# One prologue around the typed tables, all edge scores beside the mixing, and wider spacing of stages in the typed layers

### Which function is being tuned?

```python
h = jnp.maximum(_layernorm(x), 0.0)
# typed layer, twice
k, q, v = (typed_linear(h, ntype, W).reshape(n, H, DH) for W in (Wk, Wq, Wv))
kw = edge_typed(k[src], etype, W_att)
mv = edge_typed(v[src], etype, W_msg)
a = (kw * q[dst]).sum(-1) * pri.T[etype] / np.sqrt(DH)
att = softmax_by_segment(a, dst)
agg = jax.ops.segment_sum(att[:, :, None] * mv, dst, num_segments=n)
ho = typed_linear(agg, ntype, Wa) * sk + h * (1.0 - sk)
h = layer_norm(h + ho, ln_g[l], ln_b[l]); outs.append(h)
# mix, then the plain attention
x = x + layer_norm(sum(w[i] * outs[i]), agg_g, agg_b)
h = jnp.maximum(_layernorm(x), 0.0)
scores = einsum(q1[src], k1[dst]) / np.sqrt(HD) + (edge_attr_128 @ Wc + bc)
probs = softmax_by_segment(scores, dst)
out = h + zeros.at[src].add(probs * v1[dst]) @ Wo + bo
x = x + out + relu(_layernorm(out) @ W1 + b1) @ W2 + b2
```

### What does the change do?

The six stages ahead of the first typed layer become one stage, `prologue`. Its spine is the loop over 25 blocks that makes the first layer's tables, now unrolled; the small work of the other stages (order check, window masks, gates, indices) is given to single turns of the loop as `side(b)`. The counts by source block are turned: for each tile a matmul with the one-hot tile as weights and one column of ones. The edge scores leave the prologue: all 98 quads are made beside the mix, in transfers of 8 tiles instead of 4. In the typed layers the stages of a chain lie further apart in slots, and the first sum of a block gets a slot behind the renewal of the block two before it. The counts are stored as 25 rows, without the separate starts.

```diff
-def load_inputs(nc, g):
...
-def count_inversions(nc, g):
...
-EDGE_SLOTS = 4
-EDGES_EARLY = 46
...
-def prepare_inputs(nc, g, edge_scores):
...
-SOFTEN = (("scores", 0), ("ends", 1), ("back", 2), ("raise", 3), ("probs", 4))
-SUMS_HALF = (("divide", 0), ("turn_sums", 1), ("update", 2), ("renew", 3), ("root", 4), ("normalise", 5))
-TABLES_HALF = (("mask", 0), ("turn_nodes", 1), ("project", 2), ("keep_kvq", 3), ("part", 4), ("relate0", 4), ("keep0", 5), ("relate1", 5),
-               ("keep1", 6), ("relate2", 6), ("keep2", 7))
+SOFTEN = (("scores", 0), ("ends", 2), ("back", 3), ("raise", 5), ("probs", 6))
+SUMS_HALF = (("divide", 0), ("turn_sums", 2), ("update", 3), ("renew", 5), ("root", 6), ("normalise", 8))
+TABLES_HALF = (("mask", 0), ("turn_nodes", 2), ("project", 4), ("keep_kvq", 5), ("part", 6), ("relate0", 6), ("keep0", 7), ("relate1", 8),
+               ("keep1", 9), ("relate2", 10), ("keep2", 11))
 def make_plan(tables):
...
     soften = weigh = adding = half0 = half1 = 0
+    renewed = {}
     for k, grp in enumerate(GROUPS_OF):
         u = max(4 * (place(grp.lo // QUAD) + 1) + 2, soften, adding - 4)
         for name, d in SOFTEN:
             put(u + d, name, k)
-        soften = u + 5
-        weigh = max(u + 5, weigh)
+        soften = u + 7
+        weigh = max(u + 7, weigh)
         weighed = {}
         for i, (q, _, _) in enumerate(grp.parts()):
             put(weigh + i, "weigh", k, i)
             weighed[q] = weigh + i
         weigh += len(grp.parts())
         for i, (b, q, _, _) in enumerate(grp.items()):
-            adding = max(adding, weighed[q] + 1)
+            adding = max(adding, weighed[q] + 2)
+            if ITEM_AT[k, i] == BLOCK_STARTS[b] and b + 2 < BLOCKS:
+                adding = max(adding, renewed[b + 2] + 1)
             put(adding - 1, "heat", k, i)
             put(adding, "sum", k, i)
             adding += 1
...
                 half0 = max(adding, half0)
                 for name, d in SUMS_HALF:
                     put(half0 + d, name, BLOCKS - 1 - b)
-                half0 += 6
+                renewed[b] = half0 + dict(SUMS_HALF)["renew"]
+                half0 += 9
                 if tables:
                     half1 = max(half0, half1)
                     for name, d in TABLES_HALF:
                         put(half1 + d, name, BLOCKS - 1 - b)
-                    half1 += 8
+                    half1 += 12
...
-def prepare_windows(nc, g, w):
...
+EDGE_SLOTS = 4
+WIDE = 2 * QUAD
...
+    def load(self, sp, i):
+        if 2 * i < QUADS:
+            wait(sp, self.multiplied, 2 * (i - EDGE_SLOTS + 1))
+            sp.dma_start(self.edges[:, i % EDGE_SLOTS], self.g.ins["edge_attr"][:, i * WIDE * P:(i + 1) * WIDE * P])\
+                .then_inc(self.edges_in[i % EDGE_SLOTS], 16)
+    def transfers(self, sp):
+        for i in range(EDGE_SLOTS):
+            self.load(sp, i)
+        for i in range(QUADS // 2):
+            sp.wait_ge(self.kept, 2 * i + 2)
+            for h in range(2):
+                sp.dma_start(self.g.tile_rows[h, i * WIDE:(i + 1) * WIDE].rearrange("t h e -> h t e"),
+                             self.row[h * HEADS0:(h + 1) * HEADS0, i % 2].rearrange("p (t e) -> p t e", e=P)).then_inc(self.rows_out[i % 2], 16)
+            self.load(sp, i + EDGE_SLOTS)
...
+def prologue(nc, g, w):
...
+                for at in (slice(0, middle), slice(middle, BLOCKS)):
+                    sp.dma_start(g.xb[:, at, :], x_of[:, at, :]).then_inc(x_in, 16)
+                for to, of in consts_sp:
+                    sp.dma_start(to, of).then_inc(consts_in, 16)
+                for to, of in windows:
+                    sp.dma_start(to, of).then_inc(windows_in, 16)
+                for to, of in late:
+                    sp.dma_start(to, of).then_inc(late_in, 16)
+                for b in range(BLOCKS):
+                    sp.wait_ge(tab_ready, b * 3 + 3)
+                    sp.dma_start(g.rel_tab.rearrange("(n r) w -> n (r w)", r=RELS)[b * P:(b + 1) * P, :],
+                                 tab[:].rearrange("p r a d -> p (r a d)")).then_inc(tab_out, 16)
...
+                dve.wait_ge(x_in, 32)
+                for b in range(BLOCKS):
+                    v.bn_stats(parts[:, b, :], g.xb[:, b, :]).then_inc(measured, 1)
+                dve.wait_ge(measured, BLOCKS)
...
+                v.tensor_scalar(st[:, 3, :], st[:, 2, :], 1.0 / D, EPS, ALU.mult, ALU.add).then_inc(var_ready, 1)
+                def mark(i):
+                    wait(dve, summed, i - 1)
+                    v.tensor_tensor(oh[:, i % 2], spread(keys[:, i * CT:(i + 1) * CT], 2, BLOCKS), spread(g.iota[:, 0:BLOCKS], 1, CT),
+                                    ALU.is_equal).then_inc(marked, 1)
+                for i in range(4):
+                    mark(i)
+                dve.wait_ge(std_ready, 1)
+                ch(v.reciprocal(st[:, 1, :], st[:, 4, :]))
+                v.scalar_tensor_tensor(st[:, 5, :], st[:, 0, :], -0.5, st[:, 1, :], ALU.mult, ALU.mult).then_inc(shifted, 1)
+                for i in range(4, steps):
+                    mark(i)
+                mask(0)
+                dve.wait_ge(weights_in, 16 * len(weights))
+                ch(v.tensor_scalar(g.pri[:], g.pri[:], float(D // HEADS0) ** -0.5, None, ALU.mult))
+                for l in range(LAYERS):
+                    r = g.relation(0, l).rearrange("p (r d) -> p r d", d=D)
+                    v.tensor_tensor(r, r, spread(g.pri[:, l * RELS:(l + 1) * RELS], 2, D), ALU.mult).then_inc(scaled, 1)
+                for b in range(BLOCKS):
+                    if b + 1 < BLOCKS:
+                        mask(b + 1)
+                    side(b)
+                    queries_and_keys(b)
...
+                for i in range(steps):
+                    pe.wait_ge(marked, i + 1)
+                    for t in range(CT):
+                        mm = t_.matmul(totals[0:BLOCKS, i * CT + t:i * CT + t + 1], oh[:, i % 2, t, :], g.ones_bf[:, 0:1], start=True, stop=True)
+                    mm.then_inc(summed, 1)
+                pe.wait_ge(weights_in, 16 * len(weights))
+                turn_rows(0)
+                for b in range(BLOCKS):
+                    project(b)
+                    if b + 1 < BLOCKS:
+                        turn_rows(b + 1)
+                    if b == 0:
+                        pe.wait_ge(scaled, 1)
+                    relate(b)
+                    side(b)
...
+                for b in range(BLOCKS):
+                    keep_projected(b)
+                    if b + 1 < BLOCKS:
+                        keep_turned(b + 1)
+                    side(b)
+                    keep_related(b)
...
 def window_layers(nc, g):
-    with nc.sbuf_tensor("q_parts_window", [P, BLOCKS, 3, D], BF16) as g.q_parts:
-        prepare_windows(nc, g, g.w)
-        typed_tables(nc, g, 0, g.xa, name="tab0", keys_at=1)
-        stream_layer(nc, g, g.w, 0, g.xa, g.xb, g.rel_tab, g.next_tab)
-        stream_layer(nc, g, g.w, 1, g.xb, g.xa, g.next_tab, None)
+    stream_layer(nc, g, g.w, 0, g.xa, g.xb, g.rel_tab, g.next_tab)
+    stream_layer(nc, g, g.w, 1, g.xb, g.xa, g.next_tab, None)
...
 def window_attention(nc, g, out):
-    with EdgeScores(nc, g, "edges_late", EDGES_EARLY, QUADS) as edge_scores:
+    with EdgeScores(nc, g, "edges_late") as edge_scores:
         mix_layers(nc, g, "mix", beside=[
...
-            (g.w2[:], g.ins["w_2"])], edge_scores=edge_scores, kept=(10, 21, 14))
+            (g.w2[:], g.ins["w_2"])], edge_scores=edge_scores, kept=(6, 25, 14))
     with nc.sbuf_tensor("q_parts_window1", [P, BLOCKS, 3, D], BF16) as g.q_parts:
...
 def build_program(nc, ins, out):
     with ExitStack() as stack:
         g = Graph(nc, stack, ins)
-        if True:
-            with nc.sbuf_tensor("dst_rows_sb", [P, TILES + 1], I32) as g.dst_rows, nc.sbuf_tensor("range", [P, 2, TILES], F32) as g.range:
-                load_inputs(nc, g)
-                count_inversions(nc, g)
-            with EdgeScores(nc, g, "edges_early", 0, EDGES_EARLY) as edge_scores:
-                prepare_inputs(nc, g, edge_scores)
+        g.w = Windows(nc, stack)
+        with nc.sbuf_tensor("q_parts", [P, BLOCKS, 3, D], BF16) as g.q_parts:
+            prologue(nc, g, g.w)
             unordered = nc.values_load(g.unordered[0:1, 0:1], min_val=0, max_val=4 * EP,
                                        skip_runtime_bounds_check_because="a count of edges")
-            g.w = Windows(nc, stack)
...
-                edge_indices(nc, g, "cols")
                 window_layers(nc, g)
```

More of the change, by code:

```diff
@@ L413 @@
-EDGE_SLOTS = 4
-EDGES_EARLY = 46
[L417 to L461, removed]
-    def multiply(self, pe, n):
-        for _ in range(n):
-            i = self.multiplies
-            self.multiplies += 1
-            pe.wait_ge(self.edges_in[i % EDGE_SLOTS], 16 * (i // EDGE_SLOTS + 1))
-            wait(pe, self.kept, i - 1)
-            self.nc.tensor.matmul(self.sums[i % 2][0:HEADS1, :], self.g.wc[:], self.edges[:, i % EDGE_SLOTS], start=True, stop=True)\
```

(166 more changed lines are left out.)

349 lines of the change are left out of this document (212 added, 137 removed).

### What does the profiler show before the change?

How to read it: one execution, slowest core, us unless ns; L and a number is a source line. 1 busy time by engine, 2 the same in 40 slices (tenths; PEclk the granted TensorE clock), 3 DMA queues, 4 the chain that set the end, 5 groups by cost and what they waited for, 6 DMA issues and landing times. The chain is left out here.

```text
span 2857.6 us, 42814 instructions
## 1 busy us (share of the span) xinstructions
PE 1850.8 (65%) x14455; PEld 1485.2 (52%) x14456; DVE 1630.7 (57%) x4258; ACT 764.2 (27%) x1755; POOL 1539.2 (54%) x1569
## 2 busy tenths in 40 slices
PE   4379687888877568876665646566556554442498
PEld 0067576777767457776551135455444333321497
DVE  3565576677667367776565667687755222221465
ACT  4223355665544135443223200000000000000122
POOL 0000575565667277777760057777775777777100
PEclk9789789998988678877767965656556555555799
DMA  6313564555555256555545357768753332222353
GB/s 211 92 77 154 172 192 166 170 182 165 171 163 156 80 181 187 181 169 171 157 118 150 106 163 194 222 182 218 189 137 96 97 96 91 89 80 71 143 187 112
DMA packets 259791, 424.19 MB, mean 148 GB/s; under 512 B 43776, under 2 KB 179925, under 8 KB 255861
## 3 DMA queue, kind: packets, MB, share of 16 engines
q1 hardware_dynamic: 191814, 241.60, 26.7%
q0 software_dynamic: 62560, 154.65, 19.3%
q10 hardware_dynamic: 5200, 25.21, 2.2%
HBM read 285.92 MB, written 135.37 MB: 147 GB/s over the span
## 5 line engine op out<-in xcount | busy, mean ns | idle before, releaser
L2058 POOL DMA_INDIRECT stream_ring<-rel_tab,rel_idx x391 | 404.1, 1034 | 524.0 <-POOLq L279 304.2
L2579 POOL DMA_INDIRECT attend_ring<-q_tab,src_idx x391 | 371.1, 949 | 292.7 <-POOLq L279 173.8
L2058 POOL DMA_INDIRECT stream_ring<-next_tab,rel_idx x391 | 388.8, 994 | 169.5 <-issue 115.7
L2590 POOL DMA_INDIRECT messages<-attend_ring,pos x391 | 375.0, 959 | 135.5 <-issue 126.5
L2079 PE MATMUL stream_near_rows<-q_parts_window,stream_oht 128*128 128x128 bf16 x3294 | 328.5, 244 | 46.0 <-DVE layer_weights L2201 33.8
L2079 PEld LDWEIGHTS stream_near_rows<-q_parts_window,stream_oht 128*128 128x128 bf16 x3294 | 266.1, 112 | 78.1 <-issue 53.2
L2638 PE MATMUL attend_vals<-v_parts_w,attend_oht 128*128 128x128 bf16 x1647 | 175.3, 294 | 163.8 <-DVE attend_ring L2780 162.2
L2780 DVE TENSOR_TENSOR attend_ring<-attend_vals,probs_w 128x512 f32<-128x512 f32 (+1 forms) x98 | 67.6, 690 | 353.7 <-DMA messages<-attend_ring,pos 340.7
L2638 PEld LDWEIGHTS attend_vals<-v_parts_w,attend_oht 128*128 128x128 bf16 x1647 | 155.7, 136 | 209.0 <-issue 207.3
L2638 PE MATMUL attend_near_rows<-q_parts_window,attend_oht 128*128 128x128 bf16 x1647 | 194.6, 285 | 35.5 <-DVE layer_weights L2741 29.5
L2117 PE MATMUL stream_sums<-stream_ring,layer_weights 128*128 128x132 f32 x1152 | 197.6, 321 | 13.0 <-DVE stream_ring L2252 10.4
(11 more groups left out here) (339 smaller groups left out, 3754.9 us busy)
## 6 DMA issues: line engine op xcount, KB each, us to landing
messages<-zeros SPq DMA_DIRECT2D x85, 330.0 KB
finish_msgs<-messages SPq DMA_DIRECT2D x25, 1122.0 KB
rel_tab<-tab_tab SPq DMA_DIRECT2D x25, 768.0 KB
next_tab<-layer_weights ACTq DMA_DIRECT2D x25, 768.0 KB, 3.9
edges_late_edges<-edge_attr SPq DMA_DIRECT2D x52, 256.0 KB
edges_early_edges<-edge_attr SPq DMA_DIRECT2D x46, 256.0 KB
attend_oht<-by_node_marks SPq DMA_DIRECT2D x40, 256.0 KB
attend_oht<-by_node_marks SPq DMA_DIRECT2D x76, 128.0 KB
```

What stands on the lines that cost most here:

```text
L2058: nc.gpsimd.indirect_dma_start(out=ring[:, at_ring(t), 0:2 * D], out_offset=None, in_=tab_in, in_offset=bass.IndirectOffsetOnAxis(ap=g.rel ...
L2579: nc.gpsimd.indirect_dma_start(out=ring[:, at_ring(t), :], out_offset=None, in_=g.q_tab, in_offset=bass.IndirectOffsetOnAxis(ap=g.src_idx[ ...
L2590: nc.gpsimd.indirect_dma_start(out=g.messages, out_offset=bass.IndirectOffsetOnAxis(ap=g.pos[:, t:t + 1], axis=0), in_=sent[:, slot, t % Q ...
```

### What were the times without the change?

| what | value |
|---|---|
| median of 3 runs (lowest to highest) | 2856.0 us (2852.58 to 2856.64) |
| the profiled execution's own time | 2859.38 us |
| its span in the profile | 2857.6 us |
| granted TensorE clock, mean | 0.747 |
| busy: TensorE matmul, VectorE, ScalarE, GpSimd | 1850.8, 1630.7, 764.2, 1539.2 us |

### Faster or slower?

The kernel now needs 4.3% less time.

The kernel takes 2731.85 us (median of 4 runs, 2729.43 to 2733.93) where the kernel before, run beside it, takes 2856.32 us: a ratio of 0.9565, 95% interval 0.9549 to 0.9582, or 124.5 us less. The profiled execution spans 2730.8 us.

A forecast was written before the change was run, and what follows sets the result against it. The prediction took the length of the stages as the bound, since a barrier closes each. Its sum was 2856 - 115 (prologue) + 28 (mix) - 20 (typed layers) = 2749, so 2750 us, between 2695 and 2805.

The forecast's parts named there:

- the prologue's term: Ahead of the first typed layer: first gather near 185 us instead of 300, 115 us earlier.
- The loop was put at 50 us: In the new prologue: the tables start once inputs, statistics and counts are done, estimated at 50 us.
- The tables with the side work: Prologue loop: side work fits VectorE's idle half but for some 10 us, so the first gather comes near 185 us.
- The mix was put at +28 us: Beside the mix: wide transfers bring a quad from 1.55 to 1.15 us; 98 take 113 us where 52 took 80; charged 28.
- the third term: Typed layers: engines wait for each other less in the first, put at 20 us saved.
- spreading brings nothing in the second layer: Second typed layer: GpSimd holds it at 38 gathers in 50 us, so spreading the slots brings nothing.
- The way to a slower kernel that was named: Second layer: later sums hold the ring, half a us more per 391 gathers; about 2965 us without first-layer gain; slower 0.06.

### Why was the prediction right in its sum and its side, and wrong in one term?

The prediction was 2750 us (2695 to 2805) against 2731.85 us: faster, as forecast, and within the range. Its sum had three terms: the prologue -115 us, the mix +28 us, the typed layers -20 us. In the traces these are -113.9, +26.9 and -44.7 us.

The main cause of the result is the prologue. The first gather comes at 190.8 us instead of 304.7, 113.9 us earlier, because the loop over the tables starts at 42.7 us instead of 172.0. With the edge scores alone moved out of the old prologue the first gather came at 265.1 us, so 39.6 us of it is the edges that no longer hold up other work: the loop of the counts ends 22.5 us earlier, and a wait of 12.8 us at the root of the norm falls to 0.3. With the whole new prologue, but the side work put behind the loop, the first gather came at 215.5 us, so 24.7 us is the overlap of that work with the tables. The 49.6 us between these two runs are what the new stage itself shortens. Of them the scan of the counts is 19.6 us by its rows: 20.58 us where 9800 counts lie in one row, 0.95 us where they lie in 25 rows of 392. How the other 30 us fall on barriers, the turned counts, the wait for the late loads of the window masks (5.22 us) and the norm that was applied on VectorE ahead of the tables (8.3 us) was read from the trace and not separated by runs.

The Trainium skill, "DVE: opcode table, instruction layouts, handler registers and perf-mode slots", section "6. Datapath and trigger behaviour", says that the built-in scan feeds its result back to an earlier stage and so runs at half throughput. The trace agrees: the scan of 9800 elements takes 2.1 ns an element, while VectorE's weighted sum of two tensors in the mix of the kernel before takes 3.55 us for rows of 3200, 1.1 ns an element. The cost goes by the length of the row: 392 elements take 0.95 us, 2.4 ns each with the start in it, on 25 partitions, and 9800 take 20.58 us on 128.

That the prologue's term came out within 1.1 us is partly a cancellation. The loop was put at 50 us and starts at 42.7, which is 7.3 us better. The tables with the side work were put at 135 us and take 135.0 from VectorE's first mask to its last copy; a turn of the loop takes 5.22 us instead of 4.92, which is some 7 us over 24 turns, where 10 were allowed for. What follows the loop was left out of the sum: 13.1 us from that last copy to the first gather, where it was 5.2 before. The branch on the count of edges, which before came ahead of the windows, now follows the loop, and VectorE waits 9.99 us there, the end of the last store included, where it waited 4.49 us behind the old tables. So the first gather came 5.8 us later than the 185 us foretold; 4.7 us of that don't show, as the 115 us were counted from a rounded 300 us and not from 304.7.

The mix was put at +28 us, by 98 quads at 1.15 us each instead of 52 at 1.55, with the edges outlasting the mix. It measured +26.9 us: ScalarE makes the rows from 1371.3 to 1480.2 us, 1.11 us a quad, and VectorE stands 47.52 us at the end. The quads alone give 33 us by the prediction's own rates; the 5 us taken off had no row behind them, and it is the better pace that brought the mix near 28. That the wide transfers give the pace is shown: with narrow ones the mix took 43.5 us more, at 1.56 us a quad. Whether the wider loads or the wider rows do it was not varied apart. The buffers of the rows account for both paces by an estimate from their rows in the traces: with narrow rows a buffer is filled in 0.68 us and takes its next row 2.52 us later, which for two buffers of one quad is 1.6 us a quad; with wide ones two fills and 3.03 us, for two buffers of two quads, are 1.1 us a quad.

The Trainium skill, "DMA: Bandwidth & Descriptors", section "Latency and other measured facts", speaks of a fixed cost of about 2 us for a transfer, mostly the receipt from the memory. The trace is near it: those 2.52 us, the median of 94 waits, include the issue of two transfers, 0.59 us. With rows of twice the bytes it is 3.03 us, the median of 26, so a doubling of the bytes adds half a us and not twice the time.

The step that failed is the size of the third term: "engines wait for each other less, which I put at 20 us". With the old plan put back alone the kernel took 2768.4 us, so the new spacing is worth 36.6 us, nearly twice the term; in the traces 35.9 us of it lie in the first layer (674.0 us against 638.1). The prediction took a guess at a share of the waits, where the trace of the kernel before had the quantity at hand: GpSimd waited 107.1 us in the first layer for sums that free its ring, in waits of up to 19.7 us, and no plan could give back more there. The gain lies there: that wait is 28.9 us shorter after (78.2 us), and the last gather comes 28.0 us earlier within its layer. Between the 105th and the 165th gather the kernel after makes up 35 us on the one before, loses some 7 us of them elsewhere, and gains 8.5 us more at the layer's tail. These are light blocks, of few tiles, in which the node stages come in quick succession.

The spacing of the node stages is what helps: with it and the new rule for a block's first sum, but the softmax as before, the layer took 629.3 us, while the rule in the old spacing left it at 673.5. Whether the spacing needs the rule was not run. That in the old spacing each engine stands, in its fixed order, in stages whose input is not there yet fits the waits that shrink with it, as ScalarE's for the turned one-hots, from 172.5 us before to 106.2 us with the node stages alone spread; the chain of these waits was not followed one by one, so this part of the cause is argued and not shown.

The forecast that spreading brings nothing in the second layer holds within a few us, and no finer. The layer is 8.2 us shorter in the trace, 529.5 us against 537.7 before. With the old plan it also took 534.5 us (the old plan put back), 534.0 (the new rule alone) and 531.1 (the edge scores alone moved), so one plan scatters by 6.6 us. GpSimd waits only 3.7 us for sums there, and 3.0 before. The differences lie in the length of single gathers (0.97 to 0.99 us in the mean, 391 of them) and were not explained further.

The way to a slower kernel that was named, later sums that hold the ring, is real but small, and in the first layer instead of the second: the wider spacing of the softmax raises GpSimd's wait for sums from 58.7 to 78.2 us and costs 8.8 us of the layer. Without it the kernel took 2721.88 us.

### What carries over to other kernels?

A stage that fills one engine is a place to put the small work of all others: look for the stretch where one engine is at 25.00 of 25.00 us, and ask what small work of the other engines ahead of it the stage doesn't need first; here that gave 24.7 us. Size a change of order by the waits that it can shorten, read from the trace (here the 107.1 us that the gathers wait for sums), and try the parts of a new spacing apart, since one part can give back what another gains. Moving work beside a later stage is worth only the difference of the two ends: here the edge scores gave 39.6 us ahead and took 28.1 us behind.

### What did the runs show of the hardware that was not expected?

A scan on VectorE over 9800 elements in one row takes 20.58 us, as long as four turns of the tables on TensorE at 4.92 us each, although only one partition's result was used. Matmuls with 25 columns of weights and one column of data run in pairs of weight load and matmul at about 34 ns, at full granted clock: 28 of them in 0.95 us, so the 392 counts cost TensorE 13.2 us, less than the 14.5 us of VectorE's making of their one-hots.
